# Grams brought to pairs on partitions through device memory in a DLRM tower

### What is the reference?

```python
e = jnp.stack([tbl_0[ids[:, 0]], ..., tbl_25[ids[:, 25]]], axis=1)     # 512 x 26 x 128
combined = jnp.concatenate([e, r_dense_x[:, None, :]], axis=1)         # 512 x 27 x 128
interact = jnp.einsum('bfd,bgd->bfg', combined, combined)
z = interact[:, TRIU_I, TRIU_J]                                        # 512 x 351
h = jnp.concatenate([z, r_dense_x], axis=1)                            # 512 x 479
h = jnp.maximum(h @ W_top1 + b_top1, 0.0)                              # 479 x 512
h = jnp.maximum(h @ W_top2 + b_top2, 0.0)                              # 512 x 256
y = h @ W_top3                                                         # 256 x 1
```

### What was edited?

For tiles 0 to 2 `fold`, `turn_pairs` and their copies go. The Grams are copied to SBUF (for tiles 0 and 1 one copy for each of the four banks, with the products of both samples of a matmul; for tile 2 by strips as before), stored to a tensor in device memory by SyncE's queue (four transfers, or one), and loaded back from there by nine transfers, one for each three rows of the Gram, with the pairs on partitions, straight into one of two buffers `zt`. Tile 3 keeps its transposes. Each of the nine blocks has a height of its own, so that 128 partitions are used and not 126. `gram`, `pairs` and `zt` now lie in buffers that the tables used. TensorE's order is changed so that transposes of later tiles stand where folding stood. The number of gathers and looked-up tables is the same.

```diff
+BOTH = [t < 2 for t in range(TILES)]
+PIECES = [[(q, q + 1) for q in range(QUADS)] if BOTH[t] else [(0, 2), (2, 3), (3, 4)] for t in range(TILES)]
+PIECES_READY = [sum(len(p) for p in PIECES[:t]) for t in range(TILES + 1)]
+MOVED = [sum(len(p) // (1 + both) for p, both in zip(PIECES[:t], BOTH)) for t in range(TILES + 1)]
+STORES = [sum(S if both else 1 for both in BOTH[:t]) for t in range(TILES + 1)]
 J = 3
 NI = SLOTS // J
-START = [sum(J * k + J - 1 for k in range(i)) for i in range(NI + 1)]
+HEIGHTS = [2, 5, 8, 11, 14, 18, 20, 24, 26]
+START = [sum(HEIGHTS[:i]) for i in range(NI + 1)]
 PLACES = START[NI]
+assert PLACES <= P and all(h >= J * i + J - 1 for i, h in enumerate(HEIGHTS))
...
-        gram = sb("gram", [P, SLOTS, R])
-        pairs = sb("pairs", [J * R, S, PLACES])
-        zt = sb("zt", [PLACES, S, J, R])
+        gram_pair = raws[:, 0:PAIR * SLOTS * R].rearrange("p (h g r) -> p h g r", h=PAIR, g=SLOTS)
+        gram = gram_pair[:, 0, :, :]
+        pairs = upper[0][0:J * R, 0:S * PLACES].rearrange("p (s q) -> p s q", s=S)
+        zt = [upper[1][0:PLACES, S * J * R * b:S * J * R * (b + 1)].rearrange("p (s j r) -> p s j r", s=S, j=J)
+              for b in range(2)]
...
+        grams_stored = [nc.dram_tensor(f"grams{t}", (P, SLOTS * R), F32, kind="Internal").ap() for t in range(LAST)]
...
+            def turn_grams(t):
+                sp.wait_ge(gram_dve, MOVED[t + 1])
+                sp.wait_ge(gram_act, MOVED[t + 1])
+                if BOTH[t]:
+                    for strip in range(S):
+                        rows = slice(FP * strip, FP * (strip + 1))
+                        sp.dma_start(grams_stored[t][rows, :], gram_pair[rows, strip % PAIR, :, :]).then_inc(gram_stored, 16)
+                else:
+                    sp.dma_start(grams_stored[t], gram).then_inc(gram_stored, 16)
+                sp.wait_ge(gram_stored, 16 * STORES[t + 1])
+                if t >= 2:
+                    sp.wait_ge(h1_ready, 2 * (t - 1))
+                stored_rows = grams_stored[t].rearrange("(s f) c -> f s c", s=S)
+                for i in reversed(range(NI)):
+                    sp.dma_start(zt[t % 2][START[i]:START[i + 1], :, :, :].rearrange("q s j r -> q s (j r)"),
+                                 stored_rows[0:HEIGHTS[i], :, J * R * i:J * R * (i + 1)]).then_inc(zt_loaded[t % 2], 16)
+            for t in range(LAST):
+                turn_grams(t)
...
+                if t > 0:
+                    pe.wait_ge(gram_dve, MOVED[t])
+                    pe.wait_ge(gram_act, MOVED[t])
                 for q in range(QUADS):
-                    if q == 2 and t > 0:
-                        pe.wait_ge(zt_dve, t)
-                        pe.wait_ge(zt_act, t)
...
+                if n == 0 and t < LAST:
+                    pe.wait_ge(zt_loaded[t % 2], 16 * NI * (t // 2 + 1))
+                if n == 0 and t == LAST:
+                    pe.wait_ge(zt_dve, 1)
+                    pe.wait_ge(zt_act, 1)
                 for j in range(J):
                     mm = pe.matmul(bank_m[:, n // 2, (n % 2) * P:(n % 2 + 1) * P], w1p_sb[:, j, n * P:(n + 1) * P],
-                                   zt[:, :, j, :], start=False, stop=(j == J - 1), skip_group_check=True)
+                                   zt[t % 2][:, :, j, :], start=False, stop=(j == J - 1), skip_group_check=True)
...
             grams(0)
             look_up(5, range(CHUNKS[5]))
-            fold(0)
             turn_groups(1, range(2, 3))
-            turn_pairs(0)
             turn_groups(1, range(3, GROUPS[1]))
-            for n in range(C1):
-                layer_1_dense(0, n)
+            turn_groups(2, range(0, 1))
 
             grams(1)
-            layer_1(0, False)
-            fold(1)
+            layer_1(0, True)
+            turn_groups(2, range(1, 3))
             layer_2(0, 0)
+            turn_groups(2, range(3, GROUPS[2]))
             layer_2(0, 1)
-            turn_pairs(1)
-            turn_groups(2, range(0, 3))
+            grams(2)
             layer_1(1, True)
-            turn_groups(2, range(3, GROUPS[2]))
+            turn_groups(3, range(0, 1))
             layer_2(1, 0)
-            grams(2)
             layer_2(1, 1)
-            fold(2)
+            turn_groups(3, range(1, 2))
             for n in range(C1):
                 layer_1_dense(2, n)
-            turn_pairs(2)
-            turn_groups(3, range(0, 3))
+            turn_groups(3, range(2, 3))
             layer_1(2, False)
             turn_groups(3, range(3, 4))
             layer_2(2, 0)
...
             grams(3)
-            layer_3(0, TILES - 1)
-            fold(3)
+            layer_3(0, LAST)
+            fold()
             for n in range(C1):
                 layer_1_dense(3, n)
-            turn_pairs(3)
+            turn_pairs()
             layer_1(3, False)
             layer_2(3, 0)
             layer_2(3, 1)
-            layer_3(TILES - 1, TILES)
+            layer_3(LAST, TILES)
...
+        def may_write_grams(eng, t):
+            if t == 0:
+                eng.wait_ge(lo_ready, TABLES)
+            else:
+                eng.wait_ge(gram_stored, 16 * STORES[t])
+        def move_both(eng, eng_copy, done, t, banks):
+            may_write_grams(eng, t)
+            for q in banks:
+                eng.wait_ge(gram_ready, PIECES_READY[t] + q + 1)
+                eng_copy(gram_pair[:, :, :, RQ * q:RQ * (q + 1)],
+                         bank_a[:, q, 0:RQ * PAIR * SLOTS].rearrange("p (r h g) -> p h g r", h=PAIR, g=SLOTS)).then_inc(done, 1)
```

More of the change, by code:

```diff
@@ L42 @@
 WARM_UP = 12
-HALF = CHUNKS[0] // 2 * 128
+HALF = CHUNKS[0] // 2 * DIM
 GROUP = 4
@@ L50 @@
 QUADS = 4
-GRAM_PIECES = [(0, 2), (2, 3), (3, 4)]
 RQ = R // QUADS
+LAST = TILES - 1
+BOTH = [t < 2 for t in range(TILES)]
[3 more added lines that the diff above has]
+STORES = [sum(S if both else 1 for both in BOTH[:t]) for t in range(TILES + 1)]
 J = 3
 NI = SLOTS // J
-START = [sum(J * k + J - 1 for k in range(i)) for i in range(NI + 1)]
+HEIGHTS = [2, 5, 8, 11, 14, 18, 20, 24, 26]
+START = [sum(HEIGHTS[:i]) for i in range(NI + 1)]
 PLACES = START[NI]
+assert PLACES <= P and all(h >= J * i + J - 1 for i, h in enumerate(HEIGHTS))
 BANK = 512
@@ L92, in dlrm_tower @@
         whole = sb("whole", [P, chunks_of[0] * DIM])
-        raw = [sb(f"raw{i}", [P, in_ring(RAWS, i)]) for i in range(RAWS)]
+        raw_end = [sum(in_ring(RAWS, j) for j in range(i + 1)) for i in range(RAWS)]
+        raws = sb("raws", [P, raw_end[-1]])
+        raw = [raws[:, raw_end[i] - in_ring(RAWS, i):raw_end[i]] for i in range(RAWS)]
         upper = [sb(f"upper{i}", [P, max(chunks_of[k] for k in SPLITS[i::2]) * DIM]) for i in range(2)]
@@ L147, in dlrm_tower @@
         gram_dve, gram_act = sem("gram_dve"), sem("gram_act")
+        gram_stored = sem("gram_stored")
+        zt_loaded = [sem(f"zt_loaded{b}") for b in range(2)]
         fold_ready = sem("fold_ready")
@@ L175, in looked_up_bank @@
                 return bank_a[:, 2 * (u % 2):2 * (u % 2) + 2, :]
-            return bank_m[:, 1:2, :] if u == FRONT - 1 else bank_m
+            return bank_m[:, (u - FRONT) % 2:(u - FRONT) % 2 + 1, :]
         def moved_for(t):
-            return FRONT if t == 0 else sum(moves_of)
+            return FRONT if t == 0 else sum(moves_of[u] for u in range(len(UNITS)) if UNITS[u][1] <= t)
         def groups(t):
@@ L290, in look_up @@
                         if c == 0 and i == 0 and u >= FRONT:
-                            pe.wait_ge(embedded, sum(moves_of[:u]))
+                            pe.wait_ge(embedded, sum(moves_of[:FRONT]))
                         if k == 0 and c < CHUNKS[0] // 2:
@@ L343, in grams, with fold @@
                                            xt[:, t, p:p + PAIR, :], xt[:, t, p:p + PAIR, 0:SLOTS], start=True, stop=True)
-                    if q + 1 in [b for _, b in GRAM_PIECES]:
+                    if q + 1 in [b for _, b in PIECES[t]]:
                         mm.then_inc(gram_ready, 1)
-            def fold(t):
-                pe.wait_ge(gram_dve, len(GRAM_PIECES) * (t + 1))
-                pe.wait_ge(gram_act, len(GRAM_PIECES) * (t + 1))
+            def fold():
+                pe.wait_ge(gram_dve, MOVED[TILES])
+                pe.wait_ge(gram_act, MOVED[TILES])
                 for i in range(NI):
@@ L354, in fold, with turn_pairs @@
                         mm.then_inc(fold_ready, 1)
-            def turn_pairs(t):
-                pe.wait_ge(pairs_dve, t + 1)
-                pe.wait_ge(pairs_act, t + 1)
+            def turn_pairs():
+                pe.wait_ge(pairs_dve, 1)
+                pe.wait_ge(pairs_act, 1)
                 for s in range(S):
@@ L368, in layer_1_dense @@
                         pe.wait_ge(weights_loaded, 16 * 6)
-                        pe.wait_ge(embedded, moved_for(1))
+                        pe.wait_ge(embedded, moved_for(LAST))
                     else:
@@ L378, in layer_1_pairs @@
             def layer_1_pairs(t, n):
-                if n == 0:
```

(72 more changed lines are left out.)

### What does the profiler show before the change?

How to read it: one execution, slowest core, us unless ns; L and a number is a source line. 1 busy time by engine, 2 the same in 40 slices (tenths; PEclk the granted TensorE clock), 3 DMA queues, 4 the chain that set the end, 5 groups by cost and what they waited for, 6 DMA issues and landing times.

```text
span 106.8 us, 2520 instructions
## 1 busy us (share of the span) xinstructions
PE 99.8 (93%) x1017; PEld 84.2 (79%) x1017; DVE 70.4 (66%) x146; ACT 55.1 (52%) x100; POOL 65.2 (61%) x72
## 2 busy tenths in 40 slices
PE   5999987899999999999999999999999889998982
PEld 5956866587576767889997999899999678957970
DVE  4999999999999999947934274323293223275211
ACT  5553269962991993896735254432083521363021
POOL 2477777777777777777777777777777770000000
PEclk9999999999999999999999999999999999999999
DMA  2999989999882111112122221121221110000000
GB/s 56 374 358 394 373 266 333 273 348 345 283 256 90 49 54 48 49 52 55 49 55 66 55 57 49 49 55 49 69 60 49 49 49 25 6 0 0 6 0 1
DMA packets 6073, 12.96 MB, mean 121 GB/s; under 512 B 1951, under 2 KB 2719, under 8 KB 6062
## 3 DMA queue, kind: packets, MB, share of 16 engines
q1 hardware_dynamic: 3838, 8.27, 22.6%
q0 software_dynamic: 2080, 4.26, 14.9%
q10 hardware_dynamic: 144, 0.26, 0.9%
HBM read 12.79 MB, written 0.00 MB: 120 GB/s over the span
## 4 chain that ended last, share of the span: by engine, by line
PE 67%; DVE 19%; issue 5%; ACT 2%; DMA 2%; POOL 2%; DVEq 0%
PE bank_a L342 15%; PE bank_a L303 9%; PE bank_m L383 8%; DVE hot_dve L510 8%; PE bank_a L305 7%; PE bank_m L394 7%; PE bank_t L322 5%; DVE table_lo L530 4%; PE bank_a L351 4%; PE bank_m L303 4%; DVE upper L519 3%; PE bank_m L375 3%; PE bank_m L305 3%; DMA x<-in_table,ids_sb 2%; DVE xt L588 2%
## 5 line engine op out<-in xcount | busy, mean ns | idle before, releaser
L261 POOL DMA_INDIRECT x<-in_table,ids_sb x65 | 64.5, 992 | 21.8 <-issue 18.3
L510 DVE TENSOR_SCALAR hot_dve<-id_rows,row_id 128x1024 fp32r<-128x1024 int16 (+2 forms) x44 | 26.0, 640 | 0.0
L303 PE MATMUL bank_a<-hot_dve,table_hi 128*128 128x512 f32 x52 | 21.9, 421 | 0.6 <-DVE hot_dve L510 0.2
L305 PE MATMUL bank_a<-hot_dve,table_lo 128*128 128x512 f32 x52 | 20.4, 393 | 0.0
L500 DVE COPY gram<-bank_a 32x216 f32<-32x216 f32 (+1 forms) x24 | 10.7, 448 | 7.9 <-PE bank_a L342 7.5
L342 PE MATMUL bank_a<-xt 128*64 128x54 f32 x512 | 15.8, 223 | 0.0
L342 PEld LDWEIGHTS bank_a<-xt 128*64 128x64 f32 x512 | 15.3, 138 | 0.5 <-issue 0.2
L303 PEld LDWEIGHTS bank_a<-hot_dve,table_hi 128*128 128x128 f32 x52 | 9.8, 188 | 5.9 <-DVE hot_dve L510 3.8
L650 ACT COPY gram<-bank_a 32x216 f32<-32x216 f32 (+1 forms) x24 | 9.4, 391 | 9.1 <-PE bank_a L342 8.3
L671 ACT CAST table_hi<-upper 128x1024 fp32r<-128x1024 f32 (+2 forms) x10 | 10.1, 1030 | 5.8 <-DVE upper L519 5.8
L650 ACT COPY xt<-bank_t 128x512 f32<-128x512 f32 (+2 forms) x12 | 7.6, 630 | 10.6 <-PE bank_t L322 10.2
(11 more groups left out here) (50 smaller groups left out, 113.6 us busy)
## 6 DMA issues: line engine op xcount, KB each, us to landing
raw<-in_table SPq DMA_DIRECT2D x8, 512.0 KB, 7.1
x<-in_table,ids_sb POOLq DMA_INDIRECT x65, 2.7
id_rows<-in_onehot_ids SPq DMA_DIRECT2D x3, 256.0 KB, 7.6
w1p_sb<-in_w_pairs SPq DMA_DIRECT2D x1, 756.0 KB
raw<-in_table SPq DMA_DIRECT2D x1, 640.0 KB, 5.4
whole<-in_table SPq DMA_DIRECT2D x2, 256.0 KB, 4.1
w_sb<-in_w SPq DMA_DIRECT2D x1, 512.0 KB
id_rows<-in_onehot_ids ACTq DMA_DIRECT2D x1, 256.0 KB, 3.0
```

Of the source, the lines that this page charges most:

```text
L261: pool.indirect_dma_start(x[t % 2][:, s - min(K_OF[t % 2::2]), :], None, tables[f][:, :], bass.IndirectOffsetOnAxis(ap=ids_sb[:, t, f:f + ...
L303: pe.matmul(to, table_hi[(k - 1) % TABLE_RING][:, cols], hot[:, i * width:(i + 1) * width], start=(c == 0), stop=False)
L305: mm = pe.matmul(to, table_lo[(k - 1) % TABLE_RING][:, cols], hot[:, i * width:(i + 1) * width], start=False, stop=(c == CHUNKS[u] - 1))
L510: dve.tensor_scalar(hot_dve[n % RING_DVE][:, 0:width], id_rows[u][:, :], row_id[CHUNKS[u]][:, c:c + 1], None, ALU.is_equal).then_inc(hot_d ...
```

### How fast was the old version?

| | |
|---|---|
| median of 3 runs | 108.66 us (108.60 to 108.78) |
| profiled execution | 108.54 us, its span 106.8 us |
| busy TensorE (PE) | 99.8 us, 93% |
| busy VectorE, ScalarE, GpSimd | 70.4, 55.1, 65.2 us |
| granted TensorE clock | 1.00 |
| gathers (L261, GpSimd) | 65, mean 992 ns, median 2.7 us from issue to landing |
| loads of 256 KB, issue to landing | 4.1 us (SyncE's queue), 3.0 us (ScalarE's) |
| DMA share from 55 us to 94 us | 0.10 to 0.24 of 16 DMA engines |

### Did it help?

About level: a run takes 0.4% more time than it did.

The changed kernel takes 109.04 us (median of 20 runs, 108.55 to 110.34) against 108.75 us of the kernel before (20 runs, 108.44 to 109.15): the ratio is 1.004, with a 95% interval of 1.0023 to 1.0056. The ratio leaves out executions that took over 1.5% more than the fastest of their kernel (here one, 110.34 us) and lies near the ratio of the means, 109.21 to 108.78, which is why it is a little more than 109.04 / 108.75. The changed kernel is slower by some 0.4%, about 0.3 to 0.4 us, though TensorE has 39 instructions less to do and is busy for 97.5 us and not 99.8.

A forecast was written before the change was run, and what follows sets the result against it. GpSimd's gathers, 1.25 us apart, were taken to set the last stretch; about 5.0 us saved on TensorE counted 0 us off the end and 0 us in the tail, so no change: 108.6 us, range 108.2 to 109.8.

The forecast's parts named there:

- the saved 5.0 us: TensorE ahead of 85 us: three of four foldings and turnings go, about 5.0 us, taking 0 us off the end.
- the transfers just fit: Tile 2: last Gram copy near 75.0 us, two transfers of 3 to 4.1 us each, zt at 81 to 83.
- nothing of the change is in the gathers: GpSimd's gathers, 1.25 us apart: a faster outcome needs them closer together, which the change doesn't touch; faster had chance 0.17.
- late round trip of the transfers: Tile 2: out and back take 11 us, layer 1 starts at 86, 1.5 us late; 109.7 us; slower had chance 0.27.

### Why was the prediction right about the saved work and wrong about the start of the gathers?

The prediction was no change, 108.6 us, with 108.2 to 109.8 as its range and 0.27 for slower; the kernel became slower by 0.4%, 109.04 us against 108.75, ratio 1.0023 to 1.0056.

**The main cause.** A row of 65 gathers that GpSimd issues back to back sets the end in both kernels, so the work saved on TensorE shows nowhere; and in the profiled execution of the changed kernel, 109.55 us, this row starts later: its first gather at 4.29 us and not at 3.77, its second at 5.97 and not at 5.21, its last at 87.81 and not at 86.81. From the last gather to the end both profiles take 20.0 us. The gathers wait for a small load of ids on SyncE's queue, which is issued 5 ns after another load from a second queue (ScalarE's one-hot ids); in the profile of the changed kernel the other load's packets went first, and the ids landed at 4.01 us and not at 3.49. The same happens in the profiles of the changed kernel without the transfers, with matmuls in TensorE's idle time, and with four gathers left out (first gather at 4.15 to 4.28 us), and not in those of the kernel before (3.77) and of that kernel with four gathers left out (3.84). Both directions were run: with the other load moved back by 0.3 us the changed kernel takes 108.36 us, 0.9956 of the kernel before (0.992 to 0.9993), and the gathers start at 2.91 us; with the ids put second the kernel before takes 109.41 us, 1.0061 (1.0041 to 1.0081), and they start at 4.16 us. That a late start of this row lengthens the kernel is shown by this; that it is what raised the median by 0.3 us is likely, but not shown (see what stays open).

**Right: the saved 5.0 us are worth nothing.** The prediction said that TensorE would only wait longer for the same gathers. It does: three transposes in a row waited 0.62, 0.99 and 0.85 us for gathers to land, and TensorE was busy for 2.50 of 5 us there. With four gathers (5.0 us) left out of both kernels, the changed one falls to 0.9593 of 108.81 us, 104.4 us (the faster two of four executions; the other two took 106.12 and 106.67), and the one before only to 0.9888, 107.6 us. The saving shows, 3.2 us or 2.2 us with all four counted, as soon as the gathers allow it.

**Right: the transfers just fit.** For tile 2 they were to bring the pairs 6 to 8 us after the last copy of a Gram, in time for layer 1 of that tile. SyncE's issues for tile 2 in the changed kernel, the store and the nine loads:

```profile
78.16 0.35 SPq L271 DMA_DIRECT2D grams<-raws  x1
80.74 3.23 SPq L278 DMA_DIRECT2D upper<-grams  x9
```

The copies ended at 78.1 us, 3 us later than was forecast (the row of gathers was 1.0 us late, and the Grams took 5.49 us and not 3.9), and the last packet of the loads ended at 84.90 us, 6.8 us behind them. Layer 1 started at 85.45 us, directly behind a transpose for which TensorE waited until a gather had landed:

```profile
85.28 0.14 PEld L366 LDWEIGHTS bank_t<-ident,x 128*128 128x128 f32 x1 [0.33 <-DMA x<-in_table,ids_sb]
```

So the pairs came with some 0.5 us to spare, and TensorE waited 0.49 us for a gather once more at 89.01. With all stores and loads taken out the kernel takes 108.98 us, 0.06 us less.

**Wrong: that nothing of the change is in the gathers.** This is the step that failed. The prediction said that nothing of the change is in the gathers, gave the row of gathers no term, and so took it that the row would start when it did before. It starts when the ids land, and the waits on GpSimd's timeline of before (2.33 us for the ids, ahead of the first gather) show that anything that moves this landing moves the row, and with it the end. A row that sets the end has to be followed back to its first wait. The term left out measured 0.76 us at the second gather and 1.00 us at the last in the profiled execution. The median rose by 0.3 us; how much of that is this term was not measured.

**Wrong: the way in which the time would end on the slower side.** The prediction named a late round trip of the transfers, 109.7 us. The profile of the changed kernel has a time near that, 109.55 us, but of another origin; that the stated range, 108.2 to 109.8 us, holds the measured time is owed to this round trip, which did not come late, and so to luck. The fallen clock of TensorE (0.72 in the mean from 71 to 77.2 us) wasn't the origin in this profile either, as the gathers beside it kept their pace; with the idle time filled by matmuls the clock there stayed at 1.00, and the median was 109.00 us.

**What stays open.** Why the other load goes first in the changed kernel isn't settled: both loads are issued at the same times in both kernels (0.80 and 0.81 us), and neither their code nor that of GpSimd was changed. The order is seen only in the one profiled execution of each kernel. For the changed kernel that is one of the eight slower of 20 executions (109.55 to 110.34 us). The other twelve took 108.55 to 109.20 us, while the kernel before with its ids put second never took less than 109.32 us: so the twelve can hardly have started as late, and the late start fits the eight. That all eight started late is not shown.

The clock is mixed up with this. All eight slower executions have a mean clock of 0.984, but so have five of the twelve others, among them the fastest. With the idle time filled, 2 of 12 executions took over 109.5 us, too few to tell. And with the other load moved back, where the ids had a head start, the times still ran from 107.60 to 109.84 us: 107.60 to 107.85 us in the four executions with a clock of 1.00, 108.23 to 109.84 us in the eight with 0.984. So the order of the loads doesn't explain all of the spread. The changed kernel with four gathers left out shows another way to a longer time: in an execution of 106.67 us TensorE waited 2.38 us for an early gather, its clock fell to 0.50 from 18.9 to 24.3 us, and its first Grams came 3.3 us later than in the changed kernel with all gathers. Whether the same happens in the slower executions of the changed kernel itself was not seen.

And moving the other load gave the ids a better start than they have in the kernel before (first gather at 2.91 and not at 3.77 us), so the 108.36 us don't measure the change alone; the kernel before wasn't tried with the same move.

### What carries over to other kernels?

Work taken off an engine is worth what the next wait leaves of it: before counting busy time, find the row that ends last, here 65 gathers 1.25 us apart, and ask what it waits for at its very start. Where such a row hangs on one small load, issue that load well ahead of the others; 0.3 us between two loads of two queues made the changed kernel 0.7 us faster, and in the other order the kernel before 0.7 us slower, more than the whole rewrite around the Grams. A saving that measures as nothing can be tested by shortening the other row: the same four gathers left out gave 1.2 us in one kernel and up to 4.6 us in the other. And one profile is one execution: before a difference between two profiles is taken for the difference of the medians, look where these executions stand among the others of their kernel.

### What did the runs show of the hardware?

Two loads issued 5 ns apart from two queues did not start in the order of their issue in every kernel: in the kernel before, 66 packets of the ids and 18 of the other load started between 1.5 and 2.3 us, in the changed kernel 4 and 27. With 0.3 us between them the ids had all 144 of their packets started by 2.3 us, and GpSimd waited 1.48 us and not 2.85:

```profile
q1 hardware_dynamic: 144, 0.05, 29.1%
q10 hardware_dynamic: 20, 0.04, 26.0%
```

A gather took 0.94 us on GpSimd behind 57 us, where VectorE mostly copies from PSUM, in both kernels, and the transfers of Grams beside it (DMA share 0.38 against 0.22) did not lengthen it. Between 5 and 46 us, where VectorE splits tables and makes one-hots, it took mostly about 1.02 us and up to 1.35. The Trainium skill's "GPSIMD Engine Reference", in its "Key points", says that GpSimd shares its interfaces to SBUF with VectorE and contends with some of its instructions; the two durations agree with that, but no run here separated it.

TensorE's granted clock fell to the level of 1.2 GHz for a part of the stretch from 71 to 77.2 us after the engine had been busy for 2.50 of 5 us, and did not fall there when it had been busy for 4.87 of 5. A wait isn't always followed by a fall: in the changed kernel TensorE was busy for 0.74 us from 16 to 18.9 us, and its clock was 1.00 in that stretch and in the 2.7 us behind it.
